# mLSTM of a two-layer kernel: the mask kept in PSUM by signed row products, value halves made in attention, one table for the gates

**Profiler page.** The page is one execution under the profiler, slowest core; times in us unless marked ns, Lnnn a source line. Parts: engine busy times, 40 slices in busy tenths (PEclk is TensorE's granted clock), DMA queues, the critical chain, the costliest instruction groups (busy, mean ns, idle before and its releaser), DMA issues. The chain is left out here.

```text
span 508.3 us, 14939 instructions
## 1 busy us (share of the span) xinstructions
PE 417.8 (82%) x5703; PEld 317.2 (62%) x5715; DVE 390.4 (77%) x934; ACT 360.6 (71%) x677; POOL 290.0 (57%) x335
## 2 busy tenths in 40 slices
PE   6577879999999999999996664543999228999996
PEld 5447768889888888888985511431555123566664
DVE  7995877888889888888886698853677687666665
ACT  4984858989898989989965487653888435655553
POOL 2666587677675767774543073135998520766662
PEclk9758999999999999999999755755555557999999
DMA  8404300000000000000000250033000000000000
GB/s 209 132 0 98 88 3 1 3 3 4 1 0 0 3 3 0 0 1 3 4 1 1 35 95 0 1 82 59 1 3 1 2 0 2 1 1 23 22 21 23
DMA packets 19251, 11.83 MB, mean 23 GB/s; under 512 B 10064, under 2 KB 17128, under 8 KB 19192
## 3 DMA queue, kind: packets, MB, share of 16 engines
q1 hardware_dynamic: 18220, 10.07, 8.7%
q0 software_dynamic: 384, 0.60, 0.6%
q10 hardware_dynamic: 588, 0.36, 0.3%
HBM read 6.64 MB, written 1.05 MB: 15 GB/s over the span
## 5 line engine op out<-in xcount | busy, mean ns | idle before, releaser
L1131 POOL TENSOR_TENSOR gprob<-gprob 128x512 f16<-128x512 f32 x64 | 76.5, 1211 | 56.3 <-ACT gprob L1427 56.2
L2473 POOL TENSOR_TENSOR inter<-inter 128x512 f16<-128x512 f32 x30 | 34.7, 1158 | 23.7 <-ACT inter L2525 23.7
L1427 ACT CAST gprob<-gprob 128x512 f16<-128x512 f32 x64 | 38.0, 617 | 14.0 <-DVE gprob L1514 14.0
L1514 DVE SCALAR_TENSOR_TENSOR gprob<-psG,prob 128x512 f32<-128x512 f32 x64 | 41.1, 684 | 6.2 <-issue 3.7
L1506 DVE TENSOR_REDUCE negmax<-aux 128x4 bf16<-128x512 f32 x64 | 41.6, 683 | 3.0 <-PE aux L1239 2.3
L2211 POOL TENSOR_TENSOR cmat<-cmat 128x512 f16<-128x512 f32 x32 | 39.7, 1265 | 5.1 <-ACT cmat L2285 5.1
L2518 ACT ACTIVATE act_g<-psEG 128x512 f32<-128x512 f32 x32 | 19.1, 597 | 30.7 <-PE psEU L2640 30.2
L2603 DVE TENSOR_TENSOR prod<-act_g,psEU 128x512 f32<-128x512 f32 x32 | 22.0, 687 | 23.1 <-ACT act_g L2518 22.9
L1408 ACT ACTIVATE qT<-aux,biasT 128x128 f32<-128x128 f32 x124 | 35.4, 373 | 5.0 <-PE aux L1216 4.9
L1451 ACT ACTIVATE prob<-psS 128x512 f32<-128x512 f32 x64 | 34.9, 602 | 4.8 <-PE psS L1257 4.6
L1284 PE MATMUL psV<-vx,gprob 128*128 128x65 f16 x768 | 34.3, 195 | 4.5 <-issue 2.0
(11 more groups left out here) (368 smaller groups left out, 1193.9 us busy)
## 6 DMA issues: line engine op xcount, KB each, us to landing
kS<-ctxT SPq DMA_DIRECT2D x24, 64.0 KB, 2.3
out_dram<-x_sb SPq DMA_DIRECT2D x4, 256.0 KB, 2.4
qS<-qT SPq DMA_DIRECT2D x12, 64.0 KB, 3.0
raw<-in_L_xattn_Wq_dram SPq DMA_DIRECT2D x1, 512.0 KB, 10.7
raw<-in_L_xattn_Wk_dram SPq DMA_DIRECT2D x1, 512.0 KB, 8.3
raw<-in_L_xattn_Wv_dram SPq DMA_DIRECT2D x1, 512.0 KB, 6.9
raw<-in_L_xattn_Wo_dram SPq DMA_DIRECT2D x1, 512.0 KB, 6.5
w<-in_L_ffn_w_dram SPq DMA_DIRECT2D x2, 256.0 KB, 3.0
```

The lines of the kernel that those rows point to most:

```text
L1131: nc.gpsimd.tensor_tensor(side(gprob2[:, pair, 1], z), side(gprob[:, pair], z), side(gprob2[:, pair, 0], z), ALU.subtract).then_inc(gplo_r ...
L1427: nc.scalar.copy(side(gprob2[:, pair, 0], z), side(gprob[:, pair], z)).then_inc(gphi_ready, 1)
L1514: v.scalar_tensor_tensor(out=side(gprob[:, pair], z), in0=psG[z][:], scalar=1e-6 * G_UP, in1=side(prob[:, pair], z), op0=ALU.max, op1=ALU. ...
L2473: nc.gpsimd.tensor_tensor(inter2[:, ring, 1], inter[:, ring], inter2[:, ring, 0], ALU.subtract).then_inc(lo_ready, 1)
```

**Starting point.**

| | before |
|---|---|
| device time, median of 3 (lowest to highest) | 509.53 us (508.51 to 509.95) |
| profiled execution, its own time / its span | 510.03 us / 508.3 us |
| busy: PE, DVE, ACT, POOL | 417.8, 390.4, 360.6, 290.0 us |
| mean granted TensorE clock | 0.845 of full speed |
| last exchange of the FFN, DVE / ACT end | 325.69 / 327.14 us |
| first row product of the mLSTM loop | 352.42 us |
| 364 to 394 us, busy in each 10 us: PE, ACT, POOL | 9.72 / 8.99 / 10.00, 7.84 / 8.12 / 8.92, 9.99 / 8.62 / 8.52 us |
| granted clock, 332 to 422 us | 0.50 |

**Reference program.**

```python
# x, ctx: [16, 128, 128]; layer 1 attention is an mLSTM with 8 heads of 16
def _mlstm_head(q, k, v, ig, fg):                # S = 128 positions
    log_fg = jax.nn.log_sigmoid(fg)
    cs = jnp.concatenate([jnp.zeros((1, 1)), jnp.cumsum(log_fg, axis=0)], axis=0)
    log_fg_matrix = jnp.where(ltr, (cs - cs.T)[1:, 1:], -jnp.inf)   # lower triangle
    log_D = log_fg_matrix + ig.T
    max_log_D = jnp.max(log_D, axis=-1, keepdims=True)
    D = jnp.exp(log_D - max_log_D)
    C = (q @ (k.T / jnp.sqrt(16.0))) * D
    normalizer = jnp.maximum(jnp.abs(C.sum(-1, keepdims=True)), jnp.exp(-max_log_D))
    return C / (normalizer + EPS) @ v
# ig, fg = concat([q, k, v]) @ {i,f}gate_kernel + bias; q = layernorm(x), k = v = ctx
x = x + L0_attention(layernorm(x), ctx, ctx, boxes)
x = x + L0_quantised_ffn(layernorm(x))
x = x + L1_mlstm(layernorm(x), ctx, ctx)
x = x + L1_mixture_of_experts(layernorm(x))
```

**Change tried.** The exponents' mask is written into each of two PSUM banks once in the prologue and once more before batch 8. In the batches between, the row products have twice the rows (12): the parts of this batch's gain and peak, and the negated parts of the batch before, so that the old exponents are taken off and the new ones put on, with the masked places kept. Batches lie in the order 0 to 7 and 8 to 15 in place of even and odd, and the gates are laid out to match. `v2` is made by GpSimd at the end of the attention loop, where ScalarE made its high half in the FFN and GpSimd its low half at the loop's start. The gate weights' halves and biases are laid out by VectorE in the FFN in place of the mLSTM's start. The gates load one ScalarE table that has exp and ln. The restacking transfers move 32 partitions in place of 16, and a fourth part (low half times low half) is added for q and k. Each part of gain and peak leaves as soon as it is made, and the transfers of the negated parts run on the queues of sync and GpSimd. The expert low halves all come at the end of the prologue. ScalarE makes the second group's high half one batch later. There are four score banks in place of three.

```diff
+STACK = 4 * HW1
 E1 = 16
...
     for c in chunks:
-        for a in range(2):
-            row = HW1 * (2 * c + a)
-            at = 64 * a + HW1 * place
-            eng.dma_start(dest[at:at + HW1, c], halves[row:row + HW1, part]).then_inc(sem, 16)
+        eng.dma_start(dest[place:P:4, c], halves[2 * HW1 * c:2 * HW1 * c + 2 * HW1, part]).then_inc(sem, 16)
...
-            for place, part in enumerate((0, 0, 1)):
+            for place, part in enumerate((0, 0, 1, 1)):
...
+
+            v2, by_head = later["v2"], ctx_sb[:].rearrange("p b (h e) -> p b h e", h=H1)
+            order = steps["pool"].on(pool)
+            order.add(nc.gpsimd.memset(v2[:, 0, :, :, HW1:], 1.0))
+            order.add(nc.gpsimd.memset(v2[:, 1, :, :, HW1:], 0.0))
+            order.then(nc.gpsimd.tensor_copy(v2[:, 0, :, :, 0:HW1], by_head))
+            order.add(nc.gpsimd.tensor_tensor(v2[:, 1, :, :, 0:HW1], by_head, v2[:, 0, :, :, 0:HW1], ALU.subtract))
...
                 nc.scalar.activation(hi, raw, ACT.Copy, scale=W_UP).then_inc(later["moe_hi"], 1)
-            nc.scalar.copy(ahead["v2"][:, 0, :, :, 0:HW1], ctx_sb[:].rearrange("p b (h e) -> p b h e", h=H1))
 
         @block.vector
...
             order.sync()
             v.tensor_reduce(top[:, 1:2], hmax[:], AX.X, ALU.max).then_inc(top_ready, 1)
+            dve.wait_ge(later["gate_in"], 16 * 4)
+            flat_gk, gk2 = later["gk"][:].rearrange("p s k h -> p s (k h)"), later["gk2"]
+            order.then(v.tensor_scalar(gk2[:, 0], flat_gk, W_UP, None, ALU.mult))
+            order.add(v.scalar_tensor_tensor(out=gk2[:, 1], in0=flat_gk, scalar=W_UP, in1=gk2[:, 0], op0=ALU.mult,
+                                             op1=ALU.subtract))
+            order.add(v.tensor_copy(later["gb_turned"][:].rearrange("p k (r j) -> p k r j", r=2),
+                                    later["gb"][:].rearrange("p k (j r) -> p k r j", r=2)))
...
             sp.wait_ge(qhi_ready, 4)
             stack_part(sp, qS, qT2, 0, 0, qS_in)
-            stack_part(sp, qS, qT2, 2, 0, qS_in, range(0, GH - 2))
-
-            sp.wait_ge(parts_ready, NSPLIT)
+            sp.wait_ge(qlo_ready, 4)
+            stack_part(sp, qS, qT2, 3, 1, qS_in, range(0, 1))
+
             sp.wait_ge(ahead["rows_set"], 2)
             for part in range(NSPLIT):
-                sp.dma_start(rows_of(rowX, part), peak3[:, part]).then_inc(peak_in, 16)
+                sp.wait_ge(parts_ready, part + 1)
+                sp.dma_start(rows_of(rowX, part, 0), peak3[:, part]).then_inc(peak_in, 16)
+            sp.wait_ge(parts_ready, NSPLIT + 1)
+            for part in range(NSPLIT):
+                sp.dma_start(rows_of(rowX, 2 * NSPLIT + part, 1), less_peak3[:, part]).then_inc(old_peak_in, 16)
...
+            g.affine_select(out=future[:], in_=future[:], compare_op=ALU.is_gt, fill=0.0,
+                            base=0, pattern=[[-1, P]], channel_multiplier=1).then_inc(future_ready, 1)
             pool.wait_ge(qlo_ready, 4)
             stack_part(pool, qS, qT2, 1, 1, qS_lo_in)
+            stack_part(pool, qS, qT2, 3, 1, qS_lo_in, range(1, GH))
...
-            order.then(g.tensor_copy(gain3[:, 0], gain[:]))
+            g.tensor_copy(gain3[:, 0], gain[:]).then_inc(gain_parts, 1)
+            pool.wait_ge(gain_parts, 1)
             order.then(g.tensor_tensor(gain_left[:], gain[:], gain3[:, 0], ALU.subtract))
-            order.then(g.tensor_copy(gain3[:, 1], gain_left[:]))
-            order.then(g.tensor_tensor(gain_left[:], gain_left[:], gain3[:, 1], ALU.subtract))
-            g.tensor_copy(gain3[:, 2], gain_left[:]).then_inc(gain_parts, 1)
+            g.tensor_copy(gain3[:, 1], gain_left[:]).then_inc(gain_parts, 1)
+            pool.wait_ge(gain_parts, 2)
+            g.tensor_tensor(gain3[:, 2], gain_left[:], gain3[:, 1], ALU.subtract).then_inc(gain_parts, 1)
+            pool.wait_ge(gain_parts, 3)
+            g.tensor_scalar(less_gain3[:], gain3[:], -1.0, 0.0, ALU.mult, ALU.add).then_inc(gain_parts, 1)
+            pool.wait_ge(gain_parts, NSPLIT + 1)
+            for part in range(NSPLIT):
+                pool.dma_start(rows_of(rowW, 3 * NSPLIT + part, 1), less_gain3[:, part]).then_inc(old_gain_in, 16)
...
-            nc.scalar.preload_act_table(ACT.Exp)
+            nc.scalar.preload_act_table_set(EXP_LN)
...
+            act.wait_ge(ahead["rows_set"], 2)
+            for part in range(NSPLIT):
+                act.wait_ge(gain_parts, part + 1)
+                act.dma_start(rows_of(rowW, NSPLIT + part, 0), gain3[:, part]).then_inc(gain_in, 16)
             act.wait_ge(guard_psum, 1)
...
+            nc.scalar.activation(eguard[:].rearrange("p r b j -> p (r b j)"), psE[:], ACT.Exp,
...
 
         @block.vector
...
-            order.add(v.memset(ones[:], 1.0))
             for t in range(4):
...
-                    v.scalar_tensor_tensor(out=gates[:, k, odd].rearrange("p r j c -> p c (r j)"),
-                                           in0=psI[:, HALF * odd:HALF * odd + HALF, k].rearrange("p c r j -> p c (r j)"),
-                                           scalar=1.0 / W_UP, in1=gb_turned[:, k].unsqueeze(1).to_broadcast([P, HALF, H1]),
+            for k in (1, 0):
+                for r in range(2):
+                    v.scalar_tensor_tensor(out=gates[:, k, r], in0=psI[:, :, k, r], scalar=1.0 / W_UP,
+                                           in1=gb_turned[:, k, GH1 * r:GH1 * r + GH1].unsqueeze(1)
+                                           .to_broadcast([P, B, GH1]),
...
             dve.wait_ge(gatesT_psum, 1)
-            order.then(v.tensor_scalar(low[:], psF[:, 1], 0.0, None, ALU.min))
-            v.scalar_tensor_tensor(out=soft[:], in0=low[:], scalar=-2.0, in1=psF[:, 1], op0=ALU.mult,
+            order.then(v.tensor_scalar(low[:], psF[1][:, 0], 0.0, None, ALU.min))
+            v.scalar_tensor_tensor(out=soft[:], in0=low[:], scalar=-2.0, in1=psF[1][:, 0], op0=ALU.mult,
                                    op1=ALU.add).then_inc(abs_ready, 1)
             dve.wait_ge(soft_ready, 2)
-            order.then(v.tensor_tensor(low[:], low[:], soft[:], ALU.subtract))
-            order.then(v.tensor_tensor_scan(csum[:], ones[:], low[:], 0.0, ALU.mult, ALU.add))
-            v.tensor_tensor(gain[:], psF[:, 0], csum[:], ALU.subtract).then_inc(gain_ready, 1)
+            order.then(v.tensor_tensor_scan(csum[:], low[:], soft[:], 0.0, ALU.add, ALU.subtract))
...
             dve.wait_ge(gain_ready, 1)
             order.then(v.tensor_tensor_scan(peak[:], zeros[:], gain[:], MASKED, ALU.add, ALU.max))
+            v.tensor_copy(peak3[:, 0], peak[:]).then_inc(parts_ready, 1)
+            dve.wait_ge(parts_ready, 1)
+            order.then(v.tensor_tensor(peak_left[:], peak[:], peak3[:, 0], ALU.subtract))
+            v.tensor_copy(peak3[:, 1], peak_left[:]).then_inc(parts_ready, 1)
+            dve.wait_ge(parts_ready, 2)
+            v.tensor_tensor(peak3[:, 2], peak_left[:], peak3[:, 1], ALU.subtract).then_inc(parts_ready, 1)
             v.tensor_tensor(guard[:], csum[:], peak[:], ALU.add).then_inc(guard_ready, 1)
-            dve.wait_ge(guard_ready, 1)
-            for part in range(NSPLIT):
-                v.tensor_copy(peak3[:, part], peak[:]).then_inc(parts_ready, 1)
-                dve.wait_ge(parts_ready, part + 1)
-                if part < NSPLIT - 1:
-                    order.then(v.tensor_tensor(peak[:], peak[:], peak3[:, part], ALU.subtract))
-
+            dve.wait_ge(parts_ready, 3)
+            v.tensor_scalar(less_peak3[:], peak3[:], -1.0, None, ALU.mult).then_inc(parts_ready, 1)
+            for n, (raw, hi, lo) in enumerate(expert_halves(later)):
+                dve.wait_ge(later["moe_hi"], n + 1)
+                v.scalar_tensor_tensor(out=lo, in0=raw, scalar=W_UP, in1=hi, op0=ALU.mult,
+                                       op1=ALU.subtract).then_inc(later["moe_lo"], 1)
 
...
             mm.then_inc(gate_psum, 1)
-            pe.wait_ge(gates_ready, 4)
-            for k in range(2):
-                mm = nc.tensor.transpose(psF[:, k], gates[:, k].rearrange("p s r j c -> p (s r j c)"), ident[:])
-            mm.then_inc(gatesT_psum, 1)
+            for n, k in enumerate((1, 0)):
+                pe.wait_ge(gates_ready, 2 * n + 2)
+                nc.tensor.transpose(psF[k][:, 0], gates[:, k].rearrange("p r b j -> p (r b j)"),
+                                    ident[:]).then_inc(gatesT_psum, 1)
+            pe.wait_ge(future_ready, 1)
+            for g in range(G):
+                mask(pe, g)
             pe.wait_ge(guard_ready, 1)
...
 
         @block.gpsimd
         def _(pool):
-            order = steps["pool"].on(pool)
-            order.add(nc.gpsimd.tensor_tensor(v2[:, 1, :, :, 0:HW1], ctx_sb[:].rearrange("p b (h e) -> p b h e", h=H1),
-                                              v2[:, 0, :, :, 0:HW1], ALU.subtract))
-
...
 
-                for g in range(G):
-                    n = G * b + g
-                    after(pe, d_ready, n - RING + 1)
```

(134 more changed lines are left out.)

4 lines of the change are left out of this document (removed).

**After the run.** Change in run time: -1.5%.

The changed kernel takes 501.43 us (median of 4 runs, 501.25 to 503.50), beside 509.74 us for the kernel before (median of 4). The ratio is 0.9849, 95% interval 0.9818 to 0.9881, that is 8.3 us less.

What follows compares the result with a forecast made beforehand. The prediction put most of the change on the path from attention's end to the mLSTM loop's end, with ScalarE and GpSimd binding the loop afterwards. Terms: -9.3 + 1.3 = -8.0 us, giving 501.5 us, range 498.0 to 506.0.

Steps and rivals of the forecast that it cites:

- Loop: mLSTM loop: three 1.1 us stretches go, -3.3 us; thirty of 32 masks go but ScalarE and GpSimd then bind, -0.5 us.
- Expert low halves: mLSTM loop: three stretches of 1.1 us each go when these halves leave it, -3.3 us.
- Loop's start: Gain to first row product: parts leave about 1.8 us sooner, wide low halves take 1.3 us each; -0.7 us.
- its account of how the kernel could become slower: Prologue and loop: q traffic 1.5 to 2 MB delays row transfers, low halves take 1.9 us; 511.5 us, chance of slower 0.04.
- the alternation of decays and products: mLSTM loop, within the slower case: single-buffered exponents make decays and products take turns, costing 0.4 us a batch.
- Entry: FFN's end into the mLSTM: aggregation starts near 326.1, not 328.84; context products nearly bind the transposes; -2.7 us.
- gates: mLSTM gates: a 1.28 us table load, a 0.3 us subtraction, half the evictions and transposes leave the chain; -2.1 us.
- Costs: Attention's end: GpSimd's value work, +0.7 us; FFN: gate tables beside GpSimd's selects, +0.6 us; 1.3 us in all.

**Why the prediction was right, and where its steps missed.**

The forecast was 501.5 us and the kernel takes 501.43 us, but the loop's term was 3.1 us too small and the term of the loop's start 3.5 us too favourable: so that the total agrees to 0.1 us is luck. The main cause of the gain is the mLSTM loop: it went from 47.29 to 40.38 us (-6.9 us), mostly because a batch went from 2.64 to 2.23 us.

- **Loop, forecast 3.8 us, measured 6.9 us.** Of these, 3.3 us were to come from the expert low halves, which left the loop, and 0.5 us from the missing masks and the new order of ScalarE's high halves. The 3.3 us were too much (2.1 measured, below). The 0.5 us was mis-sized; it measured 4.8 us. The prediction priced GpSimd's low halves at 1.29 us each and so took 2.58 us a batch for the next limit. Its seven back-to-back pieces, 9.02 us, had one of 2.27 us among them, beside an expert low half on VectorE; undisturbed pairs took 2.27 us in the same trace, 1.13 us a piece. ScalarE's 2.57 us a batch is what the lengths of its three rows add up to (1.09, 1.22 and 0.26 us), but they overlap: of a batch of 2.64 us it stood idle 0.27, waiting for VectorE's product, and in the changed kernel three batches after the masks took 2.16 us with ScalarE never idle. What the runs showed: with the masks put back alone a batch takes 2.69 us, TensorE is busy without a gap, and the loop is 5.6 us longer; with the old order of the high halves put back alone a batch takes 2.64 us, ScalarE waits 0.3 us a batch for VectorE, and the loop is 4.9 us longer; with both put back it is 4.75 us longer. TensorE and ScalarE's wait each held the batch near 2.64 us, so either cure alone is worth nothing and the two together are worth 0.44 us a batch on average. Over fifteen intervals that is 6.6 us, less 0.9 us for the masks before batch 8 and 0.9 us for a longer tail, so 4.8 us; undoing both cost 4.75 us. With 2.1 us from the expert low halves (below) that makes the 6.9.
- **Expert low halves, forecast 3.3 us, measured 2.1 us in the kernel before.** The prediction counted three stretches of 1.1 us. Only two batches were stretched, by 1.07 us each: the first of the three wide low halves took 1.35 us and the others 2.20 us. With the low halves put back in the changed kernel's loop three intervals were stretched to 3.33 us and the loop was 2.7 us longer.
- **Loop's start, forecast 0.7 us sooner, measured 2.8 us later after the gain (10.99 us, was 8.23).** This step failed. The prediction took VectorE's expert low halves, at the end of the prologue, for the new limit and let the earlier departure of the parts of gain and peak pay; in truth the transfers were the limit: the last row landed at 349.89 and the first product came at 350.13. The gain is now ready 5.6 us after the transfers of q start, 7.4 us before, so its rows share the DMA engines with more of q (not tried by itself), and q is 2 MB in place of 1.5. With q's fourth part left out the last packet of the gain rows ended 8.08 us after the gain, with the negated parts held back 8.86 us, beside 9.92 us in the changed kernel and 7.31 us before. With the low halves taken out of the prologue the start did not move (11.15 us). So the traffic that the prediction named in its account of how the kernel could become slower was real; the alternation of decays and products that it feared from exponents in two banks did not come.
- **A limit nobody had named** stands right behind: the prologue's block ends only when GpSimd's last transfer has landed. When the negated parts were held back, all first rows had landed by 349.93, but GpSimd's last transfer landed at 356.02, its DRAIN at the block's end ended at 356.48, and the first product came at 357.02. In the changed kernel TensorE passed the block's end at 349.44, 0.45 us before its last row landed, so the two nearly tie. What the negated gain parts would cost on another queue was not tried.
- **Entry** (from the FFN's last statistics to q's last low half)**, forecast 2.7 us, measured 2.86 us**, and **gates** (from there to the gain)**, forecast 2.1 us, measured 1.78 us**: both traces bear the mechanism out. With ScalarE's value copy and VectorE's gate tables moved away the aggregation follows the statistics in 0.31 us, where it took 3.15, and one table load of 1.28 us is gone between exp and ln. No run undid these alone.
- **Costs, forecast 1.3 us, measured 0.26 us.** 0.7 us was for GpSimd's making of the value halves after attention's last piece; it ends at 284.22, before attention does, and cost nothing. The rest was for the gate tables in the FFN, which stretched the path to the second scale by 0.44 us, of which 0.18 us came back.
- **Not in the sum:** the experts' part took 0.85 us longer, with the clock granted at 0.66 of full speed in the 4 us that begin 12 us into it, 0.91 before the change, and 0.67 us were gained ahead of the first changed instruction, where the stretch from 40 to 45 us ran at a granted clock of 1.00 in place of 0.81. Both lie where the change does nothing.

The Trainium skill, page "DMA: Bandwidth & Descriptors", section "Issuing engines are not separate DMA queues", says that transfers begun on scalar, sync or gpsimd run on the same DMA engines and interleave, so that spreading them saves only issue time. The traces agree: sent from ScalarE's queue, the gain rows landed 1.84 us sooner when q's fourth part, on the queues of sync and GpSimd, was left out.

**What to carry to other kernels.**

When two engines stand within a few per cent of a loop's period, each cure alone measures as nothing; look at what the second one waits for before dropping the first. Price an engine as the next limit from stretches where nothing else disturbs it, by the distance between starts rather than by lengths that overlap. Shortening the arithmetic ahead of a transfer can bring nothing where the DMA engines still move earlier bytes: measure from the last packet. Where blocks follow one another, look at the DRAIN of each engine at a block's end; here GpSimd's waited for its transfers and sync's did not.

**What the runs showed of the hardware.**

A VectorE operation of 16 elements, 0.17 us elsewhere, lasted 6.76 us beside a GpSimd memset of 6.92 us, and an expert low half took 1.3 us alone and 2.20 us beside GpSimd's subtractions. The Trainium skill, page "SBUF — State Buffer", section "SBUF: two separate sides", describes one pair of ports that GpSimd shares with some VectorE operations (those in a two-port mode, and those with two inputs in SBUF against a GpSimd operation that reads SBUF): whichever starts first holds it for the whole instruction and the other is blocked. The expert low halves, with two inputs, agree with it; the 16-element operation, with one, does too if it ran in such a mode, which no trace here shows.

The exponents of one batch can be turned into those of the next inside PSUM by a product of 12 rows, and it takes the time of one of 6: eight of them 0.61 us either way. In the changed kernel the loop's next limit is GpSimd, busy 13.00 us out of 13, two pieces a batch at 1.12 us from start to start; ScalarE, at 2.16 us a batch, is close behind.

GpSimd's DRAIN at the end of the prologue ended 0.34 to 0.47 us after GpSimd's last transfer had landed, in all seven kernels that send the negated parts; sync's took 0.47 us and, in the kernel whose negated parts were held back, ended 1.67 us before the last packet of its queue.
